# Fewer bf16 copies of expert weights, more staging tiles, and counts spread through PSUM in an attention and mixture-of-experts kernel

**Trace summary.** One profiled execution on the slowest core, in us unless ns is written; L12 is line 12 of the kernel. 1 busy time (PEld: TensorE's weight loads), 2 busy tenths in 40 slices (PEclk: granted clock), 3 DMA queues, 4 the chain that ended last, 5 costly groups with the idle time before them and its releaser, 6 DMA issues.

```text
span 2581.3 us, 32506 instructions; the slowest of 8 cores (2551.7 to 2581.3 us)
## 1 busy us (share of the span) xinstructions
PE 1910.4 (74%) x10930; PEld 1084.8 (42%) x10930; DVE 1296.3 (50%) x1752; ACT 1026.3 (40%) x1304; POOL 236.1 (9%) x329
## 2 busy tenths in 40 slices
PE   3888878798888888876861626867778777787870
PEld 1434334343434343332320325645555555555650
DVE  4476777777777777777640543212222122222217
ACT  3567767787777767776210200101101001010114
POOL 0000000000000000010000101202112111111100
PEclk9989989999999989898986757988988889988995
DMA  9499999999999999999999786999999999999967
GB/s 287 50 115 115 115 109 119 109 113 113 116 110 116 111 109 119 107 119 137 129 136 122 151 140 157 237 250 240 251 247 233 240 247 232 235 245 248 249 157 271
DMA packets 63951, 432.78 MB, mean 168 GB/s; under 512 B 11184, under 2 KB 11600, under 8 KB 34160
## 3 DMA queue, kind: packets, MB, share of 16 engines
q0 software_dynamic: 29600, 243.70, 71.8%
q1 hardware_dynamic: 34192, 187.01, 23.0%
HBM read 611.10 MB, written 170.07 MB: 303 GB/s over the span
## 4 chain that ended last, share of the span: by engine, by line
PE 33%; DMA 19%; DVEq 18%; DVE 15%; another core or an unknown queue 7%; issue 5%; ACT 2%; ACTq 1%; SPq 0%; POOL 0%; POOLq 0%
DMA s_ring<-d_cpy 11%; DVEq L725 10%; PE pS L1286 9%; DMA s_cbc<-d_cnt 7%; DVEq L763 5%; DVE s_acc L726 5%; PE pY L1305 4%; PE pS L470 3%; PE pO L504 3%; PE pM L551 3%; PE pO L530 3%; DVE s_e L764 2%; PE pS L852 1%; ACT s_ln L662 1%
## 5 line engine op out<-in xcount | busy, mean ns | idle before, releaser
L619 ACT ACTIVATE s_e<-pS,s_bias 128x1024 bf16<-128x1024 f32 x512 | 566.7, 1114 | 242.4 <-PE pS L470 240.6
L1286 PE MATMUL pS<-s_xgT,s_ring 128*128 128x256 bf16 x4096 | 507.7, 285 | 125.9 <-DMA s_ring<-d_cpy 124.8
L1286 PEld LDWEIGHTS pS<-s_xgT,s_ring 128*128 128x128 bf16 x4096 | 413.9, 102 | 222.6 <-issue 140.4
L1316 ACT ACTIVATE s_gs<-pS 128x512 bf16<-128x512 f32 x128 | 76.4, 597 | 745.4 <-PE pS L1286 734.0
L1349 DVE TENSOR_TENSOR s_h<-pS,s_gs 128x512 bf16<-128x512 f32 x128 | 87.7, 691 | 500.1 <-PE pS L1286 490.4
L530 PE MATMUL pO<-s_e,s_v 128*128 128x512 bf16 x1024 | 300.7, 400 | 47.1 <-DVE s_e L764 46.6
L726 DVE TENSOR_TENSOR s_acc<-s_acc,s_e 128x1024 f32<-128x1024 f32 x256 | 313.7, 1225 | 23.2 <-ACT s_e L619 1.3
L470 PE MATMUL pS<-s_q,s_k 128*128 128x512 bf16 x1024 | 316.4, 392 | 8.2 <-ACT s_e L619 6.5
L1305 PE MATMUL pY<-s_ring,s_h 128*128 128x512 bf16 x1024 | 265.0, 406 | 56.5 <-DVE s_h L1349 47.6
L551 PE MATMUL pM<-s_xnT,s_w 128*128 128x512 bf16 x896 | 247.2, 383 | 28.9 <-DVE s_cmax L781 28.1
L530 PEld LDWEIGHTS pO<-s_e,s_v 128*128 128x128 bf16 x1024 | 97.8, 102 | 203.8 <-issue 120.2
(11 more groups left out here) (198 smaller groups left out, 1552.0 us busy)
## 6 DMA issues: line engine op xcount, KB each, us to landing
d_cpy<-w POOLq DMA_DIRECT2D x126, 1024.0 KB, 35.7
s_ring<-d_cpy SPq DMA_DIRECT2D x126, 1024.0 KB, 47.9
s_ring<-w POOLq DMA_DIRECT2D x66, 1024.0 KB, 19.0
s_xs<-x SPq DMA_DIRECT2D x16, 512.0 KB, 17.3
d_acc<-s_zero SPq DMA_DIRECT2D x8, 1024.0 KB, 22.6
s_xr<-x SPq DMA_DIRECT2D x16, 512.0 KB, 34.3
s_cbc<-d_cnt SPq DMA_DIRECT2D x16, 512.0 KB
s_fa<-d_acc SPq DMA_DIRECT2D x16, 512.0 KB, 6.8
```

Source lines behind the costliest of these rows:

```text
L619: s.activation(s_e[:, (n % NE) * 1024:(n % NE + 1) * 1024], pS[n % 2][:], AF.Exp, bias=s_bias[h % 2][:], scale=SCALING).then_inc(ex, 1)
L1286: mm = t.matmul(pS[i % 2][:, m * 512 + u * 256:m * 512 + (u + 1) * 256], w[:, (f0 + u) * 1024 + j * 128:(f0 + u) * 1024 + (j + 1) * 128], ...
```

**Starting point.**

| what | value |
|---|---|
| time, median of 3 runs | 2591.18 us (2585.86 to 2601.71) |
| the profiled execution | 2582.85 us, span 2581.3 us on its slowest core |
| PE, DVE, ACT busy | 74%, 50%, 40% of the span |
| 90 to 1230 us (attention) | DMA share 0.99, 114 GB/s, PE busy 942.31 us |
| 1230 to 1480 us (projection) | DMA share 0.94, 134 GB/s, PE busy 146.97 us |
| 1480 to 1573 us (selection) | DMA share 0.74, 131 GB/s, PE busy 24.65 us |
| 1700 to 2500 us (most of the experts) | DMA share 0.95 to 1.00, 235 to 246 GB/s |

**Computes.**

```python
# x: (8, 2048, 1024); per core one sequence
def attn(X):                       # 8 heads, two maps of 128 each
    A1, A2 = Q1 @ K1.T / sqrt(128), Q2 @ K2.T / sqrt(128)
    O = (softmax(A1) - lam * softmax(A2)) @ V
    O = O / sqrt(mean(O * O) + 1e-5) * rms_scale * (1 - LAMBDA_INIT)
    return O.reshape(N, 2048) @ Wo.T

def ffn(h):                        # 16 experts, each takes its best 256 of 2048 tokens
    logits = silu(h @ router_w1) @ router_w2
    probs = softmax(logits.T, axis=-1)          # over the tokens
    wts, idx = top_k(probs, 256)
    wts = wts / (wts.sum(-1) + 1e-9)
    xe = h[idx]
    y = (silu(xe @ w1) * (xe @ w2)) @ w3        # (1024 x 2048), (1024 x 2048), (2048 x 1024)
    return scatter_add(idx, y * wts)

x = x + layernorm(attn(layernorm(x)))
x = x + layernorm(ffn(layernorm(x)))
```

**Patch.** The copies fall from 126 to 104: two in the prologue, three per attention block, six in the projection. The second read of x gets seven places in place of six and is issued in another order, the normalized tiles get five places in place of four. The router weights are loaded in the prologue, `s_blk` and `s_tri` get a semaphore of their own. The counts stay in SBUF: TensorE multiplies them with one column of the identity, broadcast, so that a row of counts lands on all partitions in PSUM, in two halves of 1024, and VectorE counts from there. `att_max` runs at steps 9 and 13 in place of 10, 11 and 14.

```diff
-NCOPY = 126
+NCOPY = 104
+PRO_COPY, WO_COPY = 2, 6
...
-    s_xr = [at(k, f"s_xr{i}", [128, D], F32) for i, k in enumerate((170, 174, 178, 116, 120, 194))]
-    s_x2n = [at(104 + 2 * i, f"s_x2n{i}", [128, D], BF16) for i in range(4)]
+    s_xr = [at(k, f"s_xr{i}", [128, D], F32) for i, k in enumerate((170, 174, 178, 199, 116, 120, 194))]
+    s_x2n = [at(104 + 2 * i, f"s_x2n{i}", [128, D], BF16) for i in range(5)]
...
     def pro_gpsimd(g):
...
+        g.dma_start(s_rw1.ap().rearrange("p (c f) -> p c f", c=ND),
+                    rw1.ap().rearrange("(c p) f -> p c f", p=128)).then_inc(rw_ld, 16)
+        g.dma_start(s_rw2[:], rw2[:]).then_inc(rw_ld, 16)
+        for n in range(PRO_COPY):
+            g.wait_ge(n_xn, 8 + 4 * n)
+            copy_cast(g, n)
...
-                if st == 10 and B >= 1:
+                if st == 9 and B >= 1:
                     att_max(v, NPRE + 6 * B - 1, NPRE + 6 * B + 4)
-                if st == 11:
-                    att_max(v, NPRE + 6 * B + 1, NPRE + 6 * B + 4)
-                if st == 14:
+                if st == 13:
                     att_max(v, NPRE + 6 * B + 3, NPRE + 6 * B + 5)
...
                             att_combine(v, B - 1, first, count)
+                if st == 9:
+                    att_max(v, NPRE + 6 * B + 1, NPRE + 6 * B + 4)
...
-            for k in range(4 - B % 2):
-                g.wait_ge(ex, 16 * B + (1 + 4 * k if B % 2 == 0 else 1 + 5 * k))
-                copy_cast(g, 4 * B - B // 2 + k)
+            for k in range(3):
+                g.wait_ge(ex, 16 * B + 1 + 5 * k)
+                copy_cast(g, PRO_COPY + 3 * B + k)
...
-    XPLACE = [0, 1, 2, 3, 4, 0, 1, 2, 3, 4, 5, 3, 4, 5, 3, 4]
+    XPLACE = [0, 1, 2, 3, 4, 5, 0, 1, 2, 3, 4, 5, 6, 3, 4, 5]
+    X_BEHIND = [6, 7, 8, 9, 10, 11, 12, None, None, 13, 14, 15, None, None, None, None]
...
     def wo_sync(y):
-        for tt in range(5):
+        for tt in range(6):
             x_again(y, tt)
         for tt in range(NT):
             y.wait_ge(x2n_v, tt + 1)
-            y.dma_start(x2nre[tt], s_x2n[tt % 4][:]).then_inc(x2n_st[tt % 4], 16)
-            for k in range(tt + 5, min(tt + 6, 10)):
-                x_again(y, k)
-            if tt >= 4 and tt + 6 < NT:
-                x_again(y, tt + 6)
-        y.wait_ge(sel_v, 1)
-        y.dma_start(d_cnt.ap().rearrange("e (s t) -> (e s) t", s=8), s_cbf[:]).then_inc(sel_st, 16)
-        y.wait_ge(sel_st, 16)
-        counts_load(y, 0)
+            y.dma_start(x2nre[tt], s_x2n[tt % 5][:]).then_inc(x2n_st[tt % 5], 16)
+            if X_BEHIND[tt] is not None:
+                x_again(y, X_BEHIND[tt])
...
     def wo_gpsimd(g):
         g.wait_ge(pv_mm, 16 * NB)
-        g.dma_start(s_rw1.ap().rearrange("p (c f) -> p c f", c=ND),
-                    rw1.ap().rearrange("(c p) f -> p c f", p=128)).then_inc(rw_ld, 16)
-        g.dma_start(s_rw2[:], rw2[:]).then_inc(rw_ld, 16)
...
-        for n in range(7 * NB // 2, NCOPY):
-            g.wait_ge(wo_mm, 1 + n - 7 * NB // 2)
-            copy_cast(g, n)
+        for k in range(WO_COPY):
+            g.wait_ge(wo_mm, 1 + 2 * k)
+            copy_cast(g, NCOPY - WO_COPY + k)
...
     def ffn_sync(y):
...
-            if k == 9 and e + 2 < E:
-                counts_load(y, e + 2)
...
+    def counts_behind(e, p):
+
+        if e == 0:
+            return (1 + p // 2, p % 2) if p < 4 else None
+        return (e + 2, p // 2) if p in (1, 3) and e + 2 < E else None
...
+    def counts_spread(t, e, half):
+
+        i = ITEM[("c", (e, half))]
+        item_free(t, i)
+        if e == 0:
+            t.wait_ge(sel_v, 1)
+        for k in range(4):
+            row = 8 * e + 4 * half + k
+            mm = t.matmul(pS[i % 2][:, k * 256:(k + 1) * 256], s_identb[:, row:row + 1].to_broadcast([128, 128]),
+                          s_cbf[:], start=True, stop=True)
+        mm.then_inc(cb_mm, 1)
+
+    def indices_half(v, e, half):
+
+        v.wait_ge(cb_mm, 2 * e + half + 1)
+        src = pS[ITEM[("c", (e, half))] % 2]
+        v.drain()
+        for k in range(2):
+            le = v.tensor_scalar(s_junk[:], src[:], s_j[:, k:k + 1], None, ALU.is_le, ALU.add,
+                                 accum_out=s_idxf[:, 2 * half + k:2 * half + k + 1])
+            if k == 0:
+                v.drain()
+        le.then_inc(cb_v, 1)
...
     def ffn_tensor(t):
+        counts_spread(t, 0, 0)
+        counts_spread(t, 0, 1)
         gather_transposes(t, 0)
...
+                if counts_behind(e, p):
+                    counts_spread(t, *counts_behind(e, p))
...
-            if p == 3 and e + 2 < E:
-                indices_half(v, e + 2, 0)
-            if p == 6 and e + 2 < E:
-                indices_end(v, e + 2)
+            if counts_behind(e, p):
+                indices_half(v, *counts_behind(e, p))
```

More of the change, by code:

```diff
@@ L101, in build_program @@
     d_x2n = nc.dram_tensor("d_x2n", [T, D], BF16, kind="Internal")
-    d_cnt = nc.dram_tensor("d_cnt", [E, T], BF16, kind="Internal")
     d_wgt = nc.dram_tensor("d_wgt", [E * T, 1], F32, kind="Internal")
@@ L127, in build_program @@
     s_j = sb("s_j", [128, 2], F32)
-    s_idxf = sb("s_idxf", [128, 2], F32)
+    s_idxf = sb("s_idxf", [128, 4], F32)
     s_idx = sb("s_idx", [128, 2 * E], I32)
@@ L171, in build_program @@
            [at(126 + 4 * i, f"s_x2_{i + 2}", [128, D], F32) for i in range(14)]
-    s_xr = [at(k, f"s_xr{i}", [128, D], F32) for i, k in enumerate((170, 174, 178, 116, 120, 194))]
-    s_x2n = [at(104 + 2 * i, f"s_x2n{i}", [128, D], BF16) for i in range(4)]
-    s_rw1 = at(201, "s_rw1", [128, ND * 128], BF16)
-    s_rw2 = at(203, "s_rw2", [128, E], BF16)
+    s_xr = [at(k, f"s_xr{i}", [128, D], F32) for i, k in enumerate((170, 174, 178, 199, 116, 120, 194))]
+    s_x2n = [at(104 + 2 * i, f"s_x2n{i}", [128, D], BF16) for i in range(5)]
+    s_rw1 = at(203, "s_rw1", [128, ND * 128], BF16)
+    s_rw2 = at(205, "s_rw2", [128, E], BF16)
     s_rw2x = at(114, "s_rw2x", [128, 8 * 128], BF16)
-    s_blk = at(112, "s_blk", [128, 128], F32)
-    s_tri = at(112.5, "s_tri", [128, 128], F32)
+    s_blk = at(125, "s_blk", [128, 128], F32)
+    s_tri = at(125.5, "s_tri", [128, 128], F32)
     s_x2nT = at(182, "s_x2nT", [128, ND * 512], BF16)
@@ L185, in build_program @@
     s_key = at(199, "s_key", [128, 256], F32)
-    s_m = [at(200, "s_m0", [128, 256], F32), at(113, "s_m1", [128, 256], F32)]
+    s_m = [at(200, "s_m0", [128, 256], F32), at(201, "s_m1", [128, 256], F32)]
     s_cs = at(190, "s_cs", [128, 256], F32)
     s_one = at(191, "s_one", [128, 256], F32)
-    s_cbf = at(192, "s_cbf", [128, 256], BF16)
+    s_cbf = at(204, "s_cbf", [128, 256], BF16)
     s_wt = at(193, "s_wt", [128, 256], F32)
@@ L198, in build_program @@
     s_y = [at(186 + 4 * i, f"s_y{i}", [128, D], F32) for i in range(2)]
-    s_junk = at(194, "s_junk", [128, T], BF16)
-    s_cbc = at(198, "s_cbc", [128, T], BF16)
+    s_junk = at(194, "s_junk", [128, 1024], BF16)
     s_fa = [at(4 * i, f"s_fa{i}", [128, D], F32) for i in range(8)]
@@ L231, in build_program @@
     cp_st = sem("cp_st"); wo_ld = sem("wo_ld"); wo_mm = sem("wo_mm"); rw_ld = sem("rw_ld")
-    xr_ld = [sem(f"xr_ld{i}") for i in range(6)]; q_var = sem("q_var"); q_rstd = sem("q_rstd")
+    bt_ld = sem("bt_ld"); xr_ld = [sem(f"xr_ld{i}") for i in range(7)]; q_var = sem("q_var"); q_rstd = sem("q_rstd")
     q_nb = sem("q_nb"); y_s = sem("y_s"); x2_v = sem("x2_v"); x2n_v = sem("x2n_v")
-    x2n_st = [sem(f"x2n_st{i}") for i in range(4)]; xt_mm = sem("xt_mm"); xt_ev = sem("xt_ev")
+    x2n_st = [sem(f"x2n_st{i}") for i in range(5)]; xt_mm = sem("xt_mm"); xt_ev = sem("xt_ev")
     rt_mm = sem("rt_mm"); t1_s = sem("t1_s"); rw2_v = sem("rw2_v")
@@ L237, in build_program @@
     cnt_v = sem("cnt_v"); cnt_t = sem("cnt_t"); sel_st = sem("sel_st"); out_ok = sem("out_ok")
-    cb_ld = sem("cb_ld"); idx_v = sem("idx_v")
+    cb_mm = sem("cb_mm"); cb_v = sem("cb_v"); idx_v = sem("idx_v")
     g_ld = [sem("g_ld0"), sem("g_ld1")]; rg_ld = [sem(f"rg_ld{i}") for i in range(RING)]
@@ L863, in x2_transposes @@
         for j in range(ND):
-            tr = t.transpose(pMb[tt % 2][:, j * 128:(j + 1) * 128], s_x2n[tt % 4][:, j * 128:(j + 1) * 128],
+            tr = t.transpose(pMb[tt % 2][:, j * 128:(j + 1) * 128], s_x2n[tt % 5][:, j * 128:(j + 1) * 128],
                              s_identb[:])
@@ L871, in router @@
             t.wait_ge(o_ev, NB)
-            t.wait_ge(rw_ld, 64)
+            t.wait_ge(rw_ld, 32)
         if c >= 2:
@@ L895, in wo_vector @@
                 att_normed(v, NB - 1)
-                v.wait_ge(rw_ld, 64)
+                v.wait_ge(rw_ld, 32)
                 v.memset(s_rw2x[:], 0.0)
@@ L937, in x2_norm @@
             v.wait_ge(pv_mm, 16 * NB)
[L938 to L941, removed]
+        if tt >= 5:
+            v.wait_ge(xt_mm, tt - 4)
+            v.wait_ge(x2n_st[tt % 5], 16 * (tt // 5))
+        v.tensor_scalar(s_x2n[tt % 5][:], s_x2[tt][:], s_mv[1][:, 0:1], s_rs[1][:, 0:1],
```

(76 more changed lines are left out.)

**Predicted.** The prediction took the DMA engines to set the pace in the output projection and the expert stage. Its terms, -80 + 31 - 10 - 5 = -64, turned 2591 into about 2530 us, range 2488 to 2572.

**Effect.** New time over old: 0.9512, so faster.

The changed kernel takes 2455.06 us (median; 2454.48 to 2489.23) against 2588.52 us before on the same chip: ratio 0.9512, 95% interval 0.9471 to 0.9553, about 133 us less. The profiled execution took 2455.19 us, its span is 2453.6 us.

What follows compares the result with a forecast made beforehand.

Steps and rivals of the forecast that it cites:

- the two mechanisms that the forecast put first: DMA engines set the pace in two stages: output projection stands still for transfers (80 us back), expert stage pays (31 more).
- The term for attention: In attention, TensorE idles 28.1 us behind the bound's maxima; VectorE carries the chain, so 10 us less.
- The projection, 80 us forecast: In the output projection, 80 of 105 us of standstills for transfers come back; six copies still share the engines with x.
- five standstills of the chain of waits: In the output projection, waits for transfers of 22.27, 22.61, 28.42, 13.22 and 18.69 us, 105 us in all.
- The experts, 31 us more forecast: In the expert stage, with DMA engines full, 54 us more for casts and 23 us less for broadcasts: net 31 more.
- the counts gave back: In the expert stage, fourteen count broadcasts of 0.5 MB leave, at 3.2 us per MB: 23 us less.
- 22 x 2.4: In the expert stage, 22 matrices of 1 MB move from the cheap queue to the dear one: 54 us more.
- The strongest way to the other side: Expert casts cost 9 us per MB, 128 us less 23; projection gives back 60; about 2630 us; slower by over 1%: 0.07.
- The selection: Before the experts, the store and load of the first counts go: 5 us less.

**Why the prediction was wrong.**

Forecast were 64 us less than 2591, that is 2530 us with 2488 as the lower end; measured were 133 us less, 2455 us. The direction was right, and so were the two mechanisms that the forecast put first: transfers held the projection, and casts moved into the experts cost time there. The term for attention failed.

**The main cause.** The projection fell by 92 us because 22 fewer expert matrices are cast ahead of time, and attention by 75 us because two changes meet there; the experts took back 39. With fewer copies alone the projection went from 263 to 172 us, attention stayed at 1118 us and the experts grew by 74 us: 2566 us against 2583. With VectorE's maxima for the softmax bound moved to earlier steps alone, attention went from 1117 to 1096 us only, since TensorE then waits 55 us for weights queued behind copies, and the time did not move (ratio 0.9996, 0.9970 to 1.0021). Together attention takes 1042 us. With the maxima put back in the changed kernel attention was at 1118 us again and the time 72 us longer.

| attention, us | 126 copies | 104 copies |
|---|---|---|
| maxima at steps 10, 11, 14 | 1117 | 1118 |
| maxima at steps 9, 13 | 1096 to 1098 | 1042 |

**The maxima, 10 us forecast, 75 measured: the step that failed.** The forecast took TensorE's wait for the maxima as 28.1 us, from one line of the page, and cut it to 10 because VectorE carries attention's chain of waits. Both halves were wrong. Another line, the product that makes the next bound, waited another 80.8 us for the same maxima, and the forecast did not read it; after the change the two waits are 27.7 and 10.4 us, 70.8 us less together. And being much of the chain did not make VectorE's own work the limit: TensorE waited for VectorE to reach the maximum in its order of work, and moving it, with no instruction less, shortened the stage.

**Terms were added that do not add.** The forecast gave fewer copies no part in attention and the maxima one of their own. The runs show two limits close together: about 1117 us by the maxima, about 1097 us by the full copy queue. Removing one uncovers the other; only both removed give 1042.

**The projection, 80 us forecast, 92 measured.** That transfers held it was right, and the size came near partly by luck. The forecast added five standstills of the chain of waits to 105 us and took 80 of them back, because six copies would still share the engines with x. In the fifth, of 18.69 us, VectorE waited only 0.75 us; its waits for transfers were 88.9 us, and all of them went. Two of the standstills that the forecast gave to the second read of x were stores of normalized tiles (22.9 and 13.3 us). Nor did the forecast say which of its measures would do it. At the same length of attention, 1118 us, the projection took 172 us with fewer copies alone and 171 with the new places and the early router weights as well. At 126 copies, with the maxima moved, it took 276 us without these and 264 with them (and with two copies fewer in the stage). So they are worth at most about 12 us where the queue is overfull and next to nothing with 104 copies. Whether the copies taken out of attention or those taken out of the projection did it was not tried.

**The experts, 31 us more forecast, 39 measured, from two terms that were both too small.** The 22 casts cost 74 us, not 54 (from 936 to 1010 us with the counts broadcast by DMA; 71 us with the counts through PSUM), and the counts gave back 33 to 35 us, not 23; why more, no run shows. The forecast's 22 x 2.4 is 53, and the 22 matrices are 23.07 MB of the profile, which makes it 55; the rest is the price. It was taken from the mean of the GpSimd queue, 5.7 us per MB, which also holds the gathers and scatters. With fewer copies alone that queue took 151 us more for 23.06 MB more, 6.5 us per MB, and the queue of the copies 79 us less, 3.4 us per MB: 3.1 us per MB, where the forecast had 2.4. By this price the other 24 MB of the mixed queue, gathers and scatters, took about 3.6 us per MB, an estimate from the same rows (455 us less 54 casts of 1.05 MB at 6.5), and they pulled the mean down. The strongest way to the other side, 9 us per MB for a cast, did not happen.

**The rest.** The selection, which lost the store and load of the first counts, became 2.5 us shorter, not 5; the prologue, with the router weights and two copies in it, grew by 2.9 us.

**What to carry to other kernels.**

Before a wait is sized, add up every line that waits for the same tile, not only the line that the page shows; here the larger share stood at another line. When one engine waits for another and a queue beside them is 99% busy, size the stage for each limit alone: lifting the nearer one gives only the distance to the next, and a single change can measure as nothing though it is half of a gain. A queue that carries several kinds of transfer is priced by the difference between two kernels, not by its mean. A wait that heads the list in a stage whose DMA engines are full may only be where the shortage shows; shift it and see whether the stage moves before it is charged with its length.

**What the runs showed of the hardware.**

The time that the DMA engines spent on a cast was no constant. From 140 to 1020 us, nearly all of GpSimd's queue is casts from HBM to HBM. With the maxima moved alone that queue was 99.8% busy and moved 99.62 MB in these 880 us: 8.8 us per MB, and all eight cores agree within 0.04. With fewer copies alone it was 58.0% busy for 87.40 MB on core 5, which is 5.8 us per MB, and 86.2% busy for 88.32 MB on core 7, which is 8.6, while attention took 1117 us on both. For casts into SBUF in the expert stage the difference above is 6.5 us per MB. What makes these prices differ, no run here separates.

Moving a wait of some 196 us on TensorE from gathers to scatters and ring loads changed the time of the kernel by less than its interval: 0.9511 (0.9456 to 0.9566) against 0.9512 (0.9471 to 0.9553).
